# Half-batch stages, added probabilities on GpSimd and a dealt-out normalisation in the last attention layer

### What does this kernel compute?

```python
for e in range(4):                       # 256 tokens each
    xe = x[:, e * n:(e + 1) * n, :]
    xn = _layernorm(xe, norm_w, norm_b)
    m = d // 2 ** e                      # 256, 128, 64, 32 channels
    xm = xn[..., :m]
    qs.append(xm @ q_w[:, :m].T + q_b)   # k and v in the same way
...
attn = softmax(q @ k.T * d ** -0.5)      # all 1024 keys
attn_out = attn @ v
# out_e = attn_out[e][:, :m] @ o_w[:m, :m].T + o_b[:m], padded with zeros, plus x
x = _layernorm(x + concat(out_e))
```

### What does the change do?

- The layer uses the shared `Schedule` (which other layers of the kernel use already): a step is `(offset, kind, index)` and is run for sequence `B + offset` in turn `B`; steps whose sequence does not exist are left out.
- A turn has eight stages, one for each half of a batch. A stage has the 4 or 3 "tr" slots of its half, the 4 "pv" steps of the half before it, and up to 4 "nat" slots of the half batch three stages later.
- The pv steps multiply by V only. POOL adds the two halves of each unit's probabilities (`added`, 128x1024), and one "sum" step per batch multiplies them by ones.
- Each batch's reciprocal and scaling is done in two halves of 128 columns, each put behind a "nat" slot.
- ACT does the first normalisation, with a shift that POOL prepares; the statistics are in four pieces, POOL's normalisation too.
- `hi` and `lo` are one buffer each for all four projections; the DMAs that stack are steps of their own; `ob` is one row, added over the used columns only.

```diff
+    NSTAGE = 2 * NB
+    HKT = NT // 2
...
+    front = {0: [(1, "xT", 0), (1, "xT", 1), (1, "xT", 2), (1, "k", 0)],
+             1: [(2, "load", 0), (1, "q", 0)],
+             2: [(-1, "out", 0), (1, "stack k", 0), (1, "k", 1), (-1, "out", 1)],
+             3: [(1, "stack q", 0), (-1, "finish", 0), (-1, "finish", 1), (1, "q", 1), (-1, "finish", 2), (-1, "finish", 3)],
+             4: [(-1, "rescale", 0), (1, "stack k", 1), (-1, "rescale", 1), (1, "v", 0), (-1, "rescale", 2), (1, "rest of q", 0), (-1, "rescale", 3)],
+             5: [(2, "statistics", 0), (1, "stack q", 1), (2, "statistics", 1), (1, "v", 1), (2, "statistics", 2), (2, "statistics", 3)],
+             6: [(0, "again", 0), (2, "normalise", 0), (2, "normalise", 1)],
+             7: [(2, "normalise", 2), (2, "normalise", 3)]}
+    front[0].insert(0, (-1, "double", 0))
+    steps = []
+    for s in range(NSTAGE):
+        i, half = divmod(s, 2)
+        n = len(BATCHES[i])
+        tr = [(0, "tr", 2 * FIRST[i] + n * half + u) for u in range(n)]
+        o, was = divmod(s - 1, NSTAGE)
+        pv = [(o, "pv", HKT * was + j) for j in range(HKT)]
+        o, part = divmod(s + 3, NSTAGE)
+        units = range(FIRST[part // 2], FIRST[part // 2] + len(BATCHES[part // 2]))[2 * (part % 2):2 * (part % 2) + 2]
+        nat = [(o, "nat", 2 * u + t) for u in units for t in range(2)]
+        row = merged(nat[:len(nat) // 2], tr[:2]) + pv[:2] + merged(nat[len(nat) // 2:], tr[2:]) + pv[2:]
+        row = merged(row, front[s])
+        if half:
+            row = [step for at in row for step in ([at, (0, "add", FIRST[i] + at[2] - tr[0][2])] if at in tr else [at])]
+            row[4:4] = [(placing[0], "place", placing[1])]
+            for h in range(2):
+                at = row.index(nat[1 + h]) + 1
+                row[at:at] = [(*summing[:2], 2 * summing[2] + h)]
+        else:
+            summing = (0, "norms", i - 1) if i else (-1, "norms", NB - 1)
+            row += [(summing[0], "sum", summing[2]), (o, "mT", part // 2)]
+            placing = o, part // 2
+        steps += row
...
-        hi = sb("hi", [P, 2, T], f32r); lo = sb("lo", [P, 2, T], f32r)
+        hi = sb("hi", [P, T], f32r); lo = sb("lo", [P, T], f32r)
+        added = sb("added", [P, 4, HKT * QW])
...
+                if kind == "add":              # POOL
+                    b = OF_UNIT[i]
+                    u = i - FIRST[b]
+                    exp_done.wait(pool, X, TR.index((i, 1)) + 1)
+                    sum_done.wait(pool, X if b else X - 1, b if b else NB)
+                    add_done.by(pool.tensor_tensor(added[:, u, :], probs[:, 0, u, :], probs[:, 1, u, :], ALU.add))
...
+                if kind == "normalise":        # ACT
+                    wait_alone(act, shift_ready, X + 1)
+                    for t in (2 * i, 2 * i + 1):
+                        act.activation(xn[:, t, :], xn[:, t, :], ACT.Identity, bias=shift[:, t:t + 1], scale=first_ln.rstd[:, t:t + 1])\
...
+                if kind == "tr":               # ACT
+                    if u == FIRST[b]:
+                        pv_done.wait(act, X if b else X - 1, 2 * ((b - 1) % NB) + half + 1)
+                    behind = (FIRST[b - 1] if b else FIRST[NB - 1]) + min(u - FIRST[b] + 1, len(BATCHES[b - 1]))
+                    add_done.wait(act, X if b else X - 1, behind)
+                    exp_done.by(act.activation(probs[:, half, u - FIRST[b], :], s[:, :], ACT.Exp, scale=SCALE))
...
-                recip_ready.by(dve.reciprocal(recip[0:rows, i % 2, :], os[0:rows, 1, :]))
+                cols = slice(P * h, P * h + P)
+                recip_ready.by(dve.reciprocal(recip[0:rows, i % 2, cols], os[0:rows, 1, cols]))
...
-                    for what in range(2):      # PE
-                        for u in range(n):
-                            h = BATCHES[i][u][0]
-                            lhsT = ones[:, :] if what else V[:, parity, kt, DH * h:DH * h + DH]
-                            last = mm(os[DH * u:DH * u + DH, what, :], lhsT, probs[:, half, u, QW * j:QW * j + QW],
+                    for u in range(units):     # PE
+                        h = BATCHES[b][u][0]
+                        last = mm(OS[b % 2][DH * u:DH * u + DH, 0, :], V[:, parity, kt, DH * h:DH * h + DH],
+                                  probs[:, half, u, QW * j:QW * j + QW], start=kt == 0, stop=kt == NT - 1,
...
+                if kind == "sum":
+                    units = len(BATCHES[i])
+                    add_done.wait(pe, X, FIRST[i] + units)
+                    for j in range(HKT):
+                        for u in range(units):
+                            last = mm(OS[i % 2][DH * u:DH * u + DH, 1, :], ones[:, :], added[:, u, QW * j:QW * j + QW],
```

More of the change, by code:

```diff
@@ L1373, in nested_width_attention_layer @@
     FIRST = [sum(len(b) for b in BATCHES[:i]) for i in range(len(BATCHES))]
-    NB = len(BATCHES)
+    NU, NB = len(UNITS), len(BATCHES)
+    NSTAGE = 2 * NB
+    HKT = NT // 2
+    TR = [(FIRST[i] + u, half) for i in range(NB) for half in range(2) for u in range(len(BATCHES[i]))]
+    OF_UNIT = [i for i in range(NB) for _ in BATCHES[i]]
     USED = {(c, "k"): T for c in range(2)} | {(0, "q"): T, (1, "q"): QW}
     PROJECTIONS = [("k", 0), ("q", 0), ("k", 1), ("q", 1)]
-    def nat(i):
-        return [("nat", FIRST[i] + u, t) for u in range(len(BATCHES[i])) for t in range(2)]
@@ L1382, in tr @@
[L1382 to L1398, removed]
@@ L1456, in nested_width_attention_layer @@
         xT_ready = [signal(f"xT{i}_ready", n) for i, n in enumerate((1, 2, 1))]
-        lead_filled = signal("lead_filled", len(lead_at)); filled = signal("filled", len(rest_at))
+        filled = {o: signal(f"filled{o - schedule.offsets[0]}", sum(s[0] == o for s in schedule.plan))
+                  for o in schedule.offsets}
         hi_ready = signal("hi_ready", 4); lo_ready = signal("lo_ready", 4); v_ready = signal("v_ready", 2)
@@ L1476, in runs @@
[L1476 to L1521, removed]
@@ L1528, in _ @@
         def _(sp):
-            sp.dma_start(xn[:, :, :], tokens(x_in, 0)).then_inc(x_loaded.sem, 16)
+            x_loaded.start(sp)
+            x_loaded.by(sp.dma_start(xn[:, :, :], tokens(x_in, 0)))
             for w, src in ((wk, k_wT), (wq, q_wT), (wv, v_wT), (wo, o_wT)):
@@ L1534, in _ @@
             sp.dma_start(vb[:, :], on_all_partitions(v_b, D)).then_inc(consts, 16)
[L1535 to L1538, removed]
+            sp.dma_start(ob[:, :], on_all_partitions(o_b, D)).then_inc(consts, 16)
+            for s in (x_again, stored, *bounced.values(), *stacked, rest_stacked):
@@ L1539, in _, with piece @@
                 s.start(sp)
-            def piece(step, B, parity, next_too, is_ahead):
-                kind = step[0]
-                if kind == "load" and next_too:
+            def piece(step, X, seq, n, B):
+                _, kind, i = step
+                if kind == "load" and X:
                     for r in xT_ready:
-                        r.wait(sp, B)
+                        r.wait(sp, X - 1)
                     alone(sp)
-                    x_loaded.by(sp.dma_start(xn[:, :, :], tokens(x_in, B + 1)))
+                    x_loaded.by(sp.dma_start(xn[:, :, :], tokens(x_in, X)))
@@ L1558, in piece @@
+                    used = USED[(i, kind)]
+                    stacked[i].wait(sp, X - 1)
                     if p == ("q", 0):
-                        rest_stacked.wait(sp, B - 1)
+                        rest_stacked.wait(sp, X - 1)
                     alone(sp)
-                    lo_ready.wait(sp, B, PROJECTIONS.index(p) + 1)
+                    lo_ready.wait(sp, X, PROJECTIONS.index(p) + 1)
                     for part, source in enumerate((hi, lo)):
-                        bounced[p].by(sp.dma_start(scratch[j, part, P * c:P * c + P, 0:used], words(source[:, j, 0:used])))
@@ L1564, in piece @@
-                    bounced[p].wait(sp, B)
-                    exp_done.wait(sp, B - 2)
+                        bounced[p].by(sp.dma_start(scratch[j, part, P * i:P * i + P, 0:used], words(source[:, 0:used])))
+                if kind in ("stack k", "stack q"):
+                    sp.wait_ge(cleared, 1)
+                    sp.wait_ge(cleared_too, 3 if X else 1)
+                    bounced[kind[-1], i].wait(sp, X)
+                    exp_done.wait(sp, X - 2)
                     alone(sp)
@@ L1593, in _, with piece @@
         def _(pool):
-            x2_ready.start(pool)
-            pool.memset(Ks[96:128, 1, :, :].bitcast(f32), -1.0).then_inc(cleared_too, 1)
-            pool.wait_ge(cleared_too, 1)
+            x2_ready.start(pool); add_done.start(pool)
             pool.wait_ge(setup, NSETUP)
-            pool.wait_ge(consts, 16 * NCONST)
-            def piece(step, B, parity, next_too, is_ahead):
-                if step[0] == "statistics" and next_too:
-                    first_ln.reciprocal_root(pool, B + 1, 0)
-                if step[0] == "again":
-                    x_again.wait(pool, B)
```

(209 more changed lines are left out.)

212 lines of the change are left out of this document (75 added, 137 removed).

### What does the profiler show before the change?

One profiled execution on the slowest core, in us unless ns is written; L12 is line 12 of the kernel. 1 busy time (PEld: TensorE's weight loads), 2 busy tenths in 40 slices (PEclk: granted clock), 3 DMA queues, 4 the chain that ended last, 5 costly groups with the idle time before them and its releaser, 6 DMA issues. The chain is left out here.

```text
span 2825.5 us, 44730 instructions
## 1 busy us (share of the span) xinstructions
PE 2333.9 (83%) x18544; PEld 1439.7 (51%) x18544; DVE 1485.1 (53%) x2631; ACT 895.3 (32%) x1273; POOL 640.0 (23%) x372
## 2 busy tenths in 40 slices
PE   3899999999999985768774789883688989889996
PEld 1454555555555554656563366553455555555553
DVE  1445555555555543455553166456656666665662
ACT  0233333333333333434441222120233334333332
POOL 4122112222211201121221333342103203211212
PEclk7899999999999997989897899996799999989997
DMA  6555665555566504675675111002444245225220
GB/s 137 102 106 110 118 114 111 107 112 113 109 117 115 104 17 151 224 262 201 226 260 183 51 60 60 30 30 76 134 130 134 72 115 159 80 81 160 92 84 16
DMA packets 226968, 329.18 MB, mean 117 GB/s; under 512 B 14688, under 2 KB 164560, under 8 KB 226512
## 3 DMA queue, kind: packets, MB, share of 16 engines
q1 hardware_dynamic: 223952, 325.68, 43.4%
q10 hardware_dynamic: 2816, 0.65, 0.2%
HBM read 197.71 MB, written 127.93 MB: 115 GB/s over the span
## 5 line engine op out<-in xcount | busy, mean ns | idle before, releaser
L1666 ACT ACTIVATE l1f_probs<-l1f_slot 128x1024 f32<-128x1024 f32 x240 | 241.4, 1022 | 435.3 <-PE l1f_slot L1839 355.0
L518 DVE TENSOR_REDUCE l0a_rowmax<-l0a_slot 128x4 f32<-128x1024 f32 (+1 forms) x256 | 293.4, 1156 | 127.1 <-PE l0a_slot L631 124.2
L461 ACT ACTIVATE l0a_probs<-l0a_slot 128x1024 f32<-128x1024 f32 (+1 forms) x256 | 248.4, 971 | 337.1 <-PE l0a_slot L621 189.1
L1729 DVE TENSOR_REDUCE l1f_rowmax<-l1f_slot 128x1 f32<-128x1024 f32 x240 | 287.7, 1219 | 102.2 <-PE l1f_slot L1825 102.0
L1839 PE MATMUL l1f_slot<-l1f_Qs,l1f_Ks 128*128 128x256 f32 x960 | 188.1, 324 | 38.4 <-DVE l1f_rowmax L1729 17.0
L1839 PEld LDWEIGHTS l1f_slot<-l1f_Qs,l1f_Ks 128*128 128x128 f32 x960 | 145.1, 205 | 109.0 <-DVE l1f_rowmax L1729 30.9
L1825 PE MATMUL l1f_slot<-l1f_Ks,l1f_Qs 96*128 96x512 f32 x480 | 173.5, 456 | 26.9 <-DMA l1f_Qs<-kq_rows 15.2
L621 PE MATMUL l0a_slot<-l0a_mask,l0a_ident 128*128 128x512 bf16 (+1 forms) x512 | 150.3, 376 | 25.2 <-issue 22.9
L1784 PE MATMUL l1f_os<-l1f_probs,l1f_V 128*32 128x256 f32 x1920 | 166.2, 399 | 1.8 <-ACT l1f_probs L1666 0.9
L421 POOL TENSOR_TENSOR l0a_turned<-l0a_turned 128x512 f32<-128x512 f32 x32 | 40.7, 1272 | 559.7 <-DVE l0a_turned L504 559.7
L563 PE MATMUL l0a_O<-l0a_probs,l0a_V 128*32 128x128 f32 x3840 | 156.5, 279 | 10.1 <-issue 10.1
(11 more groups left out here) (188 smaller groups left out, 4060.0 us busy)
## 6 DMA issues: line engine op xcount, KB each, us to landing
expert_outputs<-l0f_wide SPq DMA_DIRECT2D x64, 512.0 KB, 4.0
l0f_wide<-expert_outputs SPq DMA_DIRECT2D x32, 1024.0 KB, 9.6
l0a_Qs<-qk_rows SPq DMA_DIRECT2D x96, 256.0 KB, 7.8
l0a_Ks<-qk_rows SPq DMA_DIRECT2D x96, 256.0 KB, 14.9
l1f_Ks<-kq_rows SPq DMA_DIRECT2D x48, 512.0 KB, 6.8
l0f_f<-in_dram SPq DMA_DIRECT2D x10, 2048.0 KB, 15.4
qk_rows<-l0a_hi SPq DMA_DIRECT2D x32, 512.0 KB, 2.8
qk_rows<-l0a_lo SPq DMA_DIRECT2D x32, 512.0 KB, 4.2
```

Source lines behind the costliest of these rows:

```text
L461: exp_ready.by(act.activation(probs[:, t % 2, HG * g:HG * g + HG, 0:reach, :], s[:, :, 0:reach, :], ACT.Exp, scale=SCALE))
L518: max_ready.by(dve.reduce_max(rowmax[:, t, :, 2 * g:2 * g + 2], s[:, :, :, first:2 * P], AX))
L1666: exp_done.by(act.activation(probs[:, half, u - FIRST[i], :], s[:, :], ACT.Exp, scale=SCALE))
L1729: max_done.by(dve.reduce_max(rowmax[:, 2 * u + t:2 * u + t + 1], s[:, :], AX))
```

### What were the times without the change?

| | before |
|---|---|
| median of 3 runs | 2828.81 us (2817.12 to 2829.66) |
| profiled execution, its own time | 2827.45 us |
| its span | 2825.5 us |
| mean granted clock of PE | 0.924 of full |
| busy over the span: PE | 2333.9 us (83%) |
| DVE | 1485.1 us (53%) |
| ACT | 895.3 us (32%) |
| POOL | 640.0 us (23%) |

### What was predicted before the run?

The prediction took PE to set the last layer's pace: 2829 us, minus 8 times 8.3 us (7.5 for ones, 0.8 for the rest a sequence), plus 3 us at the start, is about 2765 us, range 2740 to 2810.

### Faster or slower?

Faster: a run takes 2.9% less time than it did.

The changed kernel takes 2746.69 us (median of 4 runs, 2743.06 to 2750.46), the kernel before 2829.23 us; the ratio is 0.9713 with a 95% interval of 0.9684 to 0.9741, or 81 us less. The profiled execution took 2743.36 us (span 2740.4 us, mean granted clock 0.930).

What follows compares the result with a forecast made beforehand.

Steps and rivals of the forecast that it cites:

- 7.5 us of ones a sequence: Last layer, products with ones: 120 of 240 matmul instructions a sequence go, taking 7.5 us off, all on PE's path.
- PE sets the pace: Last layer: PE bounds a stretch of about one sequence, busy 87.7 of 97.0 us, against DVE's 62.4.
- An estimate of 2.1 us for one: POOL's sum over 1024 columns should take about 2.1 us, from 3.60 us over 2048 columns and 1.28 over 512.
- POOL's load: POOL in the last layer: fifteen sums make 31 us, 53 us with its present work, below a sequence of 88 us.
- The way to a slower kernel that the prediction named: Late POOL sums cost PE 1.5 us in each of 64 half-batch stages, 96 us, about 2860 us; slower: 0.09.
- 0.8 us a sequence off: Last layer: DVE's lighter, split work, partly offset by crowding in two of eight stages, takes 0.8 us a sequence off.
- ACT has room: Last layer: ACT, busy 33.5 of 97.0 us, can take about 4 us a sequence of normalisation from DVE.
- 3 us: Layer's start: the single hi and lo buffer makes the first projections wait for one another, costing 3 us.

### Why was the prediction right on the time and wrong on the cause?

The forecast was 2765 us with a range of 2740 to 2810 us; 2746.69 us was measured, 82 us off the time where 64 us were forecast. That the sum came out near was luck: its largest term brought nothing, and terms put at 0.8 us a sequence or at nothing made the gain.

**The main cause.** Most of the gain is the new list of steps in half-batch stages. With all the products with ones, whole reciprocals, the normalisation on DVE and no sums on POOL, the kernel in the new order took 2776.96 us, ratio 0.981: 54 of the 81 us. That kernel also had the smaller parts of the change (statistics in pieces, one `hi` and one `lo` buffer, `ob` as one row); no run separates the order from them. Halving the reciprocals and giving the normalisation to ACT on top of that brought it to 2737.73 us, ratio 0.9686: 35 us more. The third part, half the products with ones for sums on POOL, moved the ratio from 0.9686 to 0.9713, which is 8 us the wrong way, with intervals that overlap: it brought nothing. The parts are not independent: beside POOL's sums the same two changes of DVE's work are worth 68 us (0.9953 against 0.9713), not 35.

**The step that failed: 7.5 us of ones a sequence, "all of it on PE's path".** The prediction took PE to set the pace, so that all the matmul time removed would leave the total. The size of the work was right. PE's busy time in `l1f_os` fell by 8.1 us a sequence, and in full-clock time (busy time times granted clock, stretch by stretch) PE did 75.2 us a sequence instead of the 81.7 us of the changed kernel with the ones put back and no sums on POOL. But the time that this freed was given back. With the ones put back a sequence took 88.5 us, PE busy 81.7 us at full clock and idle 6.8 us; without them it took 88.7 us, busy 78.3 us and idle 10.4 us, with 5.2 us of PE's work at half clock. PE's freed time turned into waits for DVE's row maxima (2.6 us a sequence with the ones put back, 5.8 us without) and into a slower clock. The two largest of these waits, over four sequences, first with the ones put back and then in the changed kernel (engine, line waited for, us in total, times, longest):

```profile
PE l1f_slot L1791 <- DVE l1f_rowmax L1676: 7.4, 20, 0.4
PE l1f_slot L1782 <- DVE l1f_rowmax L1676: 1.5, 7, 0.3
PE l1f_slot L1805 <- DVE l1f_rowmax L1684: 13.0, 24, 2.1
PE l1f_slot L1796 <- DVE l1f_rowmax L1684: 8.0, 16, 1.0
```

POOL's sums are the smaller part of what took it: in the changed kernel without them, where the halved products with ones read a constant buffer and give wrong softmax sums, a sequence took 86.8 us, PE busy 77.1 and idle 9.6 us, 3.4 us of its work at half clock. So measured, the missing ones were worth 16 us in the new order and 24 us in the old one (33 us within the layer, in its traced execution), where 60 us had been forecast. The error was to read 90% busy as "PE sets the pace": three slots and a list in fixed order tie PE to DVE's next read, as the waits for row maxima show.

**The sums on POOL.** An estimate of 2.1 us for one was near (2.37 us measured), and so was POOL's load (53 us forecast, 54.9 us measured a sequence). That it would then cost nothing was wrong. Taking the sums and the waits for them away took off 24 us by the ratios (0.9713 to 0.9628): 1.9 us in each steady sequence, and the rest, about 12 us, at the layer's end, where PE waited 6.5 and 3.0 us for them with nothing else to do. The way to a slower kernel that the prediction named, sums that come late, was real but only about a quarter of the size it gave (96 us), and it stood mostly at the end and not in each stage.

**Idle time and order, "0.8 us a sequence off".** This is the term that was far too small. From the kernel before to the changed one with the ones put back, a sequence lost 12.1 us with the same matmuls; 8.6 us of these come with the new order before DVE's work is dealt out. Only 1.1 us of the 8.6 is idle time. The other 7.5 us is PE's busy time, 90.6 to 83.1 us. Part of it is the clock: PE worked 10.7 us a sequence at half clock before and 3.6 us in the new order, which at twice the speed is worth 3.5 us. In the kernel before, PE waited 2.42 us for a row maximum ahead of the output products, and they then ran at the lower clock: those of 256 columns took 504 and 538 ns by the mean of their two groups, against 379 ns in the new order. Around one such wait the busy times in stretches of 8 us were (PEclk is third from the end):

```profile
2312.77:2320.77 8.00, 5.85 (x56) 2.98 (x50) 6.62 (x7) 0.00 (x0) 0.00 (x0) 1.00 0.00 0
2320.77:2328.77 8.00, 7.73 (x30) 6.74 (x31) 4.35 (x9) 0.61 (x1) 0.00 (x0) 0.60 0.01 2
2328.77:2336.77 8.00, 6.16 (x30) 4.27 (x30) 7.69 (x21) 5.42 (x7) 3.19 (x3) 0.93 0.00 0
```

The same four instructions for scores took 1.20 us in the second of these stretches and 0.73 us in the third:

```profile
2326.39 1.20 PE L1839 MATMUL l1f_slot<-l1f_Qs,l1f_Ks 128*128 128x256 f32 x4
2331.37 0.73 PE L1839 MATMUL l1f_slot<-l1f_Qs,l1f_Ks 128*128 128x256 f32 x4 [0.18 <-ACT l1f_probs L1666]
```

The remaining 3 to 4 us a sequence of shorter busy time at the same instructions and full clock (84.9 against 81.4 us of full-clock time) is left open; no run isolates it.

**"ACT has room" for the normalisation.** Right, and worth far more than the 4 us of DVE work. Put back on DVE in the changed kernel it cost 51 us: 6.9 us in each sequence, since beside POOL's sums and its doubling a piece takes 1219 ns on DVE instead of 501 in the kernel before, and 11.9 us before ACT's first `xT`, 28.8 against 17.0 us after the first load's issue. There the first normalisation stands behind a memset of 6.88 us on DVE, and its eight pieces take 9.53 us, against 4.04 us on ACT. The sums are not all of it: in the new order without them a piece on DVE still took 929 ns, as POOL's doubling now falls beside it.

**"3 us" for the single hi and lo buffer at the start.** No run isolates this term, and no such loss shows: from the first load's issue to the second sequence's first `xT` the layer took 103.2 us before and 77.2 us after.

The Trainium skill, "SBUF — State Buffer", section "Who interferes with whom", says that a DVE `tensor_scalar` may run in a mode that takes a pair of ports shared with GpSimd, that the loser blocks for the whole instruction, and that a `tensor_reduce` never contends on this chip. The traces agree beside POOL's sums: DVE's pairs of normalisation took 4.39 us against 0.73 us with POOL idle, and row maxima 1217 ns with the sums on POOL and 1218 ns without. They do not show it beside every POOL instruction: in the kernel before, eight pieces took 3.45 us in all on DVE from 2237.83 us on, while POOL ran its own eight `tensor_scalar` of 128x256 from 2236.15 us for 9.82 us.

### What carries over to other kernels?

A high busy share does not show that an engine sets the pace. Where two engines pass buffers through a few slots in a fixed order, work taken from the busier one may come back as waits and, on PE, as a lower granted clock; compare busy time, idle time and clock of a steady stretch before counting removed matmuls as time. Work moved to POOL is not free because POOL has idle time: count what DVE runs beside it, and what waits for POOL at the end of the layer, when no other sequence fills the gap.

### What did the runs show of the hardware?

- More matmuls with the clock up: with 120 more matmul instructions a sequence and no sums on POOL the granted clock was 1.00 instead of 0.96, and the sequence took 88.5 instead of 88.7 us. Without sums on POOL in either kernel, it was 1.00 and 88.5 us with these instructions, 0.98 and 86.8 us without. The Trainium skill, "TensorE: Matmul & The Clock Gate", section "What's actually happening", says that the clock's two levels follow how busy PE has been. The traces agree at the ends: PE was busy 92% of the sequence in the kernel at 1.00, and 81% in the one at 0.91, which had the normalisation on DVE and whole reciprocals. In between the busy share does not give the order: the kernel before, at 90%, had 0.94, and the changed one without sums on POOL, at 89%, had 0.98.
- A small DVE instruction can suffer as much as a large one beside POOL: the `tensor_scalar` on 128x8 of the layer norm took 172 ns with no sums on POOL and 1108 ns with them (means of four), while the statistics of 128x256 took 411 ns in both. First the changed kernel, then the one with the ones put back and no sums on POOL:

```profile
L173 DVE TENSOR_SCALAR l1f_first_mv<-l1f_first_mv 128x8 f32<-128x8 f32 x4 | 4.4, 1108 | 0.1
```

```profile
L173 DVE TENSOR_SCALAR l1f_first_mv<-l1f_first_mv 128x8 f32<-128x8 f32 x4 | 0.7, 172 | 0.1
```

- ACT was not held up beside POOL: its normalisation of 128x256 took 590 ns with the sums and 589 ns without.
